# One-span compares, a rearranged first chain, and a reordered clearing and load of x in the sorting stage of a four-layer graph network

### What does this kernel compute?

```python
edge_index = jnp.stack([src, dst])
deg = jnp.maximum(jax.ops.segment_sum(jnp.ones(dst.shape, jnp.float32), dst, num_segments=1250), 1.0)
h = jnp.maximum(_layernorm(x, axis=-1), 0.0)
x = x + _L0_gnn_ref(h, src, dst, deg, ...)     # mean over neighbours, two linears, layer norm
h = jnp.maximum(_layernorm(x, axis=-1), 0.0)
x = x + _L1_gnn_ref(h, edge_index, edge_weight, ...)          # two weighted GCN convolutions
h = jnp.maximum(_layernorm(x, axis=-1), 0.0)
x = x + _L2_gnn_ref(h, edge_index, edge_attr_128, ...)        # messages of node and edge, GRU
h = jnp.maximum(_layernorm(x, axis=-1), 0.0)
x = x + _L3_gnn_ref(h, edge_weight1, ...)                     # weighted sum, linear
return x
```

### What does the change do?

- The compares `hot_part` are issued one span (128x510) at a time; before, one instruction took 4 to 8 spans. The prefix scan in `places` is issued as 11 scans of 168 columns each; before, it was one of 1848 columns, and the differences taken after it fall away.
- In the first chain the source compare is issued in two halves and the product that counts pairs follows in two halves; the first sums of spans come ahead of the wait for that product; the second sums come after the first batch is released; the two low parts of the node numbers are made out of two copies that ScalarE adds, instead of by masks and conversions.
- The batches and groups of summed spans between span 10 and span 30 are cut finer, and the product for the second order stands earlier among the folding products.
- x is loaded ahead of the third folded matrix's store. The first norms come ahead of the clearing of the adjacency, which is done in ten pieces, one with each tile's output of layer 0.

```diff
--- before.py
+++ after.py
@@ -181,8 +181,8 @@
         SIDE = P // NT
         FIRST_SPANS = 4
         O_PARTS = [0, FIRST_SPANS, 12, 20, 28, SPANS]
-        BATCHES = [0, 1, 2, FIRST_SPANS, 6, 10, 20, 30, SPANS]
-        SUMMED = [0, 1, 2, FIRST_SPANS, 6, 10, 15, 20, 25, 30, SPANS]
+        BATCHES = [0, 1, 2, FIRST_SPANS, 6, 10, 16, 22, 26, 30, SPANS]
+        SUMMED = [0, 1, 2, FIRST_SPANS, 6, 10, 13, 16, 19, 22, 26, 30, SPANS]
         HALF = P // 2
         scur = [0]
 
@@ -224,6 +224,7 @@
         same_place, same_tile = temp(SIDE), temp(NT)
         kept = temp(NT * SIDE).rearrange("p (s j) -> p s j", s=NT)
         by_row = temp(NT)
+        src_1, dst_1 = temp(J), temp(J)
         by_cell = temp(CELLS).rearrange("p (d s) -> p d s", d=NT)
         row_p = temp(1)
         wt_t, w1t_t = temp(J), temp(J)
@@ -232,7 +233,6 @@
         tri = temp(P)
         onesq = temp(P)
         ptot = temp(B2)
-        pcum = temp(B2)
         before = temp(B1)
         base_i = temp(B1, I32)
         base_t = temp(B1, I32)
@@ -348,6 +348,7 @@
         sums1_ready = sem("sums1_ready")
         cells_known, own_apart, own_equal, own_ready = sem("cells_known"), sem("own_apart"), sem("own_equal"), sem("own_ready")
         row_known, row_ready = sem("row_known"), sem("row_ready")
+        ends_raised = sem("ends_raised")
         tiles_hot, counts_summed = sem("tiles_hot"), sem("counts_summed")
         weights_copied = sem("weights_copied")
         base_ready = sem("base_ready")
@@ -536,14 +537,15 @@
             for k, v in enumerate((b0, gamma0, beta0)):
                 sp.dma_start(vec[:, k], v.rearrange("(a f) -> a f", a=1).to_broadcast([P, D])).then_inc(vec_loaded, 16)
             for gate in range(3):
+                if gate == 2:
+                    sp.wait_ge(sorted_all, 1)
+                    sp.wait_ge(x_free, 1)
+                    for t in range(NT):
+                        m = P if t + 1 < NT else LAST
+                        sp.dma_start(xs[0:m, t], x_in[t * P:t * P + m, :]).then_inc(xe_loaded[t], 16)
                 sp.wait_ge(act_read, A[("c", gate)] + 1)
                 sp.dma_start(wt_dram[f"m{gate}"], m_out.rearrange("p k f -> p (k f)")).then_inc(m_stored, 16)
                 sp.dma_start(c_dram[gate], c_out).then_inc(m_stored, 16)
-            sp.wait_ge(sorted_all, 1)
-            sp.wait_ge(x_free, 1)
-            for t in range(NT):
-                m = P if t + 1 < NT else LAST
-                sp.dma_start(xs[0:m, t], x_in[t * P:t * P + m, :]).then_inc(xe_loaded[t], 16)
 
             for t in range(1, NT + 2):
                 if t <= NT:
@@ -873,6 +875,9 @@
                 nc.scalar.activation(ap, ap, ACT.Sqrt).then_inc(root_ready, 1)
 
 
+            act.wait_ge(ends_loaded, 16 * 4)
+            nc.scalar.activation(src_1, srci, ACT.Copy, bias=1.0)
+            nc.scalar.activation(dst_1, dsti, ACT.Copy, bias=1.0).then_inc(ends_raised, 1)
             act.wait_ge(row_known, 1)
             nc.scalar.activation(row_of, iob_f[:, 0:SPANS].unsqueeze(2).to_broadcast([P, SPANS, P]), ACT.Abs,
                                  bias=row_p).then_inc(row_ready, 1)
@@ -1184,11 +1189,13 @@
 
                 groups = J // SIDE
                 b = to_dve("pairs")
-                pe.wait_ge(tiles_hot, 2)
                 dst_hots, src_hots = (a[:, 0:NT].rearrange("p b (k q) -> p q (b k)", q=groups) for a in (oh, cs))
-                for q in range(groups):
-                    ins = nc.tensor.matmul(b[0:NT * SIDE, 0:NT * SIDE], dst_hots[:, q], src_hots[:, q],
-                                           start=q == 0, stop=q == groups - 1)
+                for half in range(2):
+                    pe.wait_ge(tiles_hot, half + 2)
+                    c = slice(half * NT * SIDE // 2, (half + 1) * NT * SIDE // 2)
+                    for q in range(groups):
+                        ins = nc.tensor.matmul(b[0:NT * SIDE, c], dst_hots[:, q], src_hots[:, q, c],
+                                               start=q == 0, stop=q == groups - 1)
                 ins.then_inc(for_dve, 1)
 
             def count_spans(job, spans, last):
@@ -1238,13 +1245,15 @@
             rank_spans(4)
             turn_weights(4)
             rank_spans(5)
+            rank_spans(6)
             turn_weights(5)
-            rank_spans(6)
+            rank_spans(7)
             turn_weights(6)
-            rank_spans(7)
+            rank_spans(8)
             turn_weights(7)
+            rank_spans(9)
             turn_weights(8)
-            rank_spans(8)
+            rank_spans(10)
             turn_weights(9)
 
             def fold(gate, products):
@@ -1261,13 +1270,13 @@
             pe.wait_ge(b2_ready, 1)
             pe.wait_ge(act_read, wj[7])
             fold(0, range(0, 2))
-            rank_spans(9)
+            rank_spans(11)
             fold(0, range(2, 5))
-            fold(1, range(KT + 1))
-            fold(2, range(0, 2))
+            fold(1, range(0, 2))
             pe.wait_ge(totals_ready, 1)
             sort_products("prefix2", B2)
-            fold(2, range(2, KT + 1))
+            fold(1, range(2, KT + 1))
+            fold(2, range(KT + 1))
 
             pe.wait_ge(sorted_all, 1)
             b = to_dve("tables")
@@ -1575,15 +1584,18 @@
             vstt(cell_f[:, 0:J], dt_f, float(NT), st_f, ALU.mult, ALU.add).then_inc(cells_known, 1)
             vtt(oh, iob_f[:, 0:B2].unsqueeze(2).to_broadcast([P, B2, J]),
                 dt_f.unsqueeze(1).to_broadcast([P, B2, J]), ALU.is_equal).then_inc(tiles_hot, 1)
-            vtt(cs[:, 0:NT], iob_f[:, 0:NT].unsqueeze(2).to_broadcast([P, NT, J]),
-                st_f.unsqueeze(1).to_broadcast([P, NT, J]), ALU.is_equal).then_inc(tiles_hot, 1)
+            for half in (slice(0, NT // 2), slice(NT // 2, NT)):
+                vtt(cs[:, half], iob_f[:, half].unsqueeze(2).to_broadcast([P, NT // 2, J]),
+                    st_f.unsqueeze(1).to_broadcast([P, NT // 2, J]), ALU.is_equal).then_inc(tiles_hot, 1)
 
             def hot_part(q):
 
-                c = slice(SPAN * O_PARTS[q], min(SPAN * O_PARTS[q + 1], J))
-                n = c.stop - c.start
-                vtt(oh1[:, c], iob_f[:, 0:B1].unsqueeze(1).to_broadcast([P, n, B1]),
-                    cell_f[:, c].unsqueeze(2).to_broadcast([P, n, B1]), ALU.is_equal).then_inc(hot1_ready, 1)
+                for g in range(O_PARTS[q], O_PARTS[q + 1]):
+                    n = min(SPAN, J - SPAN * g)
+                    c = slice(SPAN * g, SPAN * g + n)
+                    ins = vtt(oh1[:, c], iob_f[:, 0:B1].unsqueeze(1).to_broadcast([P, n, B1]),
+                              cell_f[:, c].unsqueeze(2).to_broadcast([P, n, B1]), ALU.is_equal)
+                ins.then_inc(hot1_ready, 1)
 
             dve.wait_ge(cells_known, 1)
             hot_part(0)
@@ -1618,6 +1630,8 @@
                 nc.vector.tensor_copy(base_b[0:SPANS], base_i[0:SPANS]).then_inc(base_ready, 1)
 
             both = slice(0, NT * SIDE)
+            dve.wait_ge(hot1_ready, 1)
+            sum_spans(0)
             dve.wait_ge(for_dve, V["pairs"] + 1)
             vtt(kept[both], dve_bank("pairs")[both, 0:NT * SIDE].rearrange("p (s j) -> p s j", s=NT),
                 same_place[both].unsqueeze(1).to_broadcast([NT * SIDE, NT, SIDE]), ALU.mult).then_inc(dve_read, 1)
@@ -1626,8 +1640,6 @@
             vtt(by_cell[both], same_tile[both].unsqueeze(2).to_broadcast([NT * SIDE, NT, NT]),
                 by_row[both].unsqueeze(1).to_broadcast([NT * SIDE, NT, NT]), ALU.mult).then_inc(counts_summed, 1)
             sum_before("early")
-            dve.wait_ge(hot1_ready, 1)
-            sum_spans(0)
             dve.wait_ge(for_dve, V["total"] + 1)
             vts(cnti[:, 0:CELLS], dve_bank("total")[:, 0:CELLS], float(P - 1), None, ALU.add).then_inc(dve_read, 1)
             dve.wait_ge(dve_read, V["total"] + 1)
@@ -1636,13 +1648,9 @@
             link(nc.vector.tensor_tensor_scan(endp[:, 0:CELLS], nsup[:, 0:CELLS], nsup[:, 0:CELLS], 0.0, ALU.add, ALU.max))
             link(vtt(offs[:, 0:CELLS], endp[:, 0:CELLS], nsup[:, 0:CELLS], ALU.subtract))
             base_rows()
-            vts(t_i, srci, P - 1, None, ALU.bitwise_and)
-            vts(t_j, dsti, P - 1, None, ALU.bitwise_and)
-            sum_spans(1)
-            nc.vector.tensor_copy(st_f, t_i)
-            link(nc.vector.tensor_copy(dt_f, t_j))
-            vts(pay1[:, :, 0], st_f, 1.0, -1.0, ALU.add, ALU.mult)
-            link(vts(pay1[:, :, 1], dt_f, 1.0, None, ALU.add))
+            dve.wait_ge(ends_raised, 1)
+            vstt(pay1[:, :, 0], st_f, float(P), src_1, ALU.mult, ALU.subtract)
+            link(vstt(pay1[:, :, 1], dt_f, -float(P), dst_1, ALU.mult, ALU.add))
 
             def pick_spans(n):
 
@@ -1684,6 +1692,7 @@
                 link(vstt(sum_a[:, c], sum_a[:, c], float(CELL_CHUNKS + SPARE), sum_b[:, c], ALU.mult, ALU.add))
                 nc.vector.tensor_copy(idx1[:, c], sum_a[:, c]).then_inc(order_ready[0], 1)
                 if n == 0:
```

(33 more changed lines are left out.)

### What does the profiler show before the change?

One profiled execution on the slowest core, in us unless ns is written; L12 is line 12 of the kernel. 1 busy time (PEld: TensorE's weight loads), 2 busy tenths in 40 slices (PEclk: granted clock), 3 DMA queues, 4 the chain that ended last, 5 costly groups with the idle time before them and its releaser, 6 DMA issues.

```text
span 1332.9 us, 20259 instructions
## 1 busy us (share of the span) xinstructions
PE 1180.8 (89%) x4285; PEld 744.4 (56%) x4285; DVE 1017.0 (76%) x2140; ACT 586.2 (44%) x1465; POOL 723.4 (54%) x834
## 2 busy tenths in 40 slices
PE   3568559759999999999998899999999899998998
PEld 3343224334444444558876555555555688886787
DVE  8994675359999998642387689999999998888533
ACT  4231111157777721220011288888888733334211
POOL 5877777768888824676677266666766000000000
PEclk9888879979999999999999999999999999999999
DMA  5878402230000055333225677777777100002231
GB/s 165 282 261 285 157 10 81 73 118 29 18 21 25 12 207 173 113 122 126 82 83 171 207 228 245 231 239 230 239 241 216 38 1 0 1 1 91 79 99 38
DMA packets 89962, 167.89 MB, mean 126 GB/s; under 512 B 16396, under 2 KB 44942, under 8 KB 88116
## 3 DMA queue, kind: packets, MB, share of 16 engines
q1 hardware_dynamic: 62324, 102.69, 23.5%
q0 software_dynamic: 25440, 59.96, 14.5%
q10 hardware_dynamic: 2144, 4.59, 1.1%
HBM read 115.96 MB, written 51.23 MB: 125 GB/s over the span
## 4 chain that ended last, share of the span: by engine, by line
PE 62%; POOL 12%; issue 10%; DVE 8%; DMA 4%; DVEq 3%; ACT 1%; POOLq 0%; SPq 0%; ACTq 0%
PE pb L1421 11%; POOL cell_rows L751 9%; PE pb L1313 7%; PE pb L1321 6%; PE pb L1516 5%; PE pb L1489 4%; PE pb L1491 4%; PE pb L1490 4%; PE pb L1286 4%; PE pb L1435 3%; DMA cell_rows<-tiles,gidx 3%; PE pb L1437 2%; PE pb L1438 2%; PE pb L1164 2%; DVE arena L1851 2%
## 5 line engine op out<-in xcount | busy, mean ns | idle before, releaser
L801 POOL DMA_INDIRECT dst_rows<-ering,gidx x168 | 172.5, 1027 | 102.4 <-issue 75.8
L751 POOL DMA_INDIRECT cell_rows<-tiles,gidx x167 | 177.8, 1065 | 53.0 <-issue 42.9
L1421 PE MATMUL pb<-arena 128*128 128x512 f32 x368 | 188.9, 596 | 4.1 <-ACT arena L1031 4.1
L855 POOL DMA_INDIRECT arena<-p_rows,arena x96 | 99.4, 1036 | 68.3 <-issue 27.6
L2009 DVE TENSOR_TENSOR arena<-pb,arena 128x512 f32<-128x512 f32 x184 | 122.2, 683 | 6.8 <-DMA arena<-p_rows,arena 3.4
L916 ACT ACTIVATE arena<-iota,free 128x128 f32<-128x128 f32 x266 | 92.5, 395 | 66.4 <-PE pb L1286 39.4
L1286 PE MATMUL pb<-arena 128*128 128x384 f32 x268 | 96.7, 504 | 22.8 <-POOL arena L808 22.8
L855 POOL DMA_INDIRECT arena<-p_rows,ws x88 | 93.7, 1065 | 42.5 <-issue 24.9
L1437 PE MATMUL pb<-high,low 128*128 128x512 f32 x138 | 107.9, 782 | 1.9 <-DVE arena L2024 1.2
L1286 PE MATMUL pb<-tiles,arena 128*128 128x384 f32 x264 | 94.8, 502 | 14.9 <-DVE arena L1853 9.2
L2016 DVE SCALAR_TENSOR_TENSOR low<-arena,high 128x512 fp32r<-128x512 f32 x138 | 95.0, 689 | 12.9 <-ACT high L1038 11.5
(11 more groups left out here) (338 smaller groups left out, 2610.8 us busy)
## 6 DMA issues: line engine op xcount, KB each, us to landing
dst_rows<-ering SPq DMA_DIRECT2D x24, 511.5 KB, 14.4
ering<-in_edge_attr_dram SPq DMA_DIRECT2D x41, 256.0 KB
arena<-adj SPq DMA_DIRECT2D x10, 640.0 KB, 3.9
arena<-dst_rows SPq DMA_DIRECT2D x24, 264.0 KB, 4.3
arena<-wt_gru SPq DMA_DIRECT2D x48, 128.0 KB, 3.9
ws<-dst_rows SPq DMA_DIRECT2D x22, 264.0 KB, 4.1
arena<-in_x_dram SPq DMA_DIRECT2D x18, 256.0 KB, 7.7
arena<-in_L_gnn_W_hh_dram SPq DMA_DIRECT2D x3, 1024.0 KB, 9.3
```

Of the source, the lines that this page charges most:

```text
L751: nc.gpsimd.indirect_dma_start(cell_rows[:, :], bass.IndirectOffsetOnAxis(gidx[:, SPAN * a + k:SPAN * a + k + 1], 0), cring[:, a, k], None ...
L801: nc.gpsimd.indirect_dma_start(dst_rows[:, :], bass.IndirectOffsetOnAxis(gidx[:, k:k + 1], 0), ering[:, k, :], None).then_inc(e_scattered[ ...
L855: nc.gpsimd.indirect_dma_start(rows[:, k % GROUP, :], None, p_rows[:, :], bass.IndirectOffsetOnAxis(edge_rows(k).bitcast(I32)[:, 0, DE:DE ...
L1421: nc.tensor.matmul(e_bank(k)[:], erowT[:, k % 4], w1e_sb, start=True, stop=True).then_inc(edge_mm, 1)
```

### How fast was the old version?

| what | value |
|---|---|
| time, median of 3 runs | 1336.24 us (1335.96 to 1340.15) |
| the profiled execution's own time | 1334.63 us |
| its span in the trace | 1332.9 us |
| mean granted TensorE clock | 0.962 of full speed |
| busy: TensorE matmul / VectorE / GpSimd / ScalarE | 1180.8 / 1017.0 / 723.4 / 586.2 us |
| first scatter into `cell_rows` (L751) starts | 25.14 us |
| 167 such scatters | 177.8 us busy, mean 1065 ns, 53.0 us idle before them |
| last chain, share of its lines | PE 62%, POOL 12% (of it L751 9%), issue 10%, DVE 8%, DMA 4% |

### What was predicted before the run?

Up to 278 us GpSimd's 167 scatters were taken to set the end. Fifth span 6 us plus scan 2.5 us, less about 0.5 for short hold-ups, gave 8 us off: 1328.2 us, range 1322.5 to 1333.0.

### Did it help?

Run time stayed within half a per cent, down by 0.18%.

| | before | after |
|---|---|---|
| time, median of 20 runs each | 1339.4 us (1333.8 to 1342.5) | 1336.1 us (1333.6 to 1339.2) |
| ratio after/before, 95% interval | | 0.9982 [0.9973, 0.9990] |
| span of the profiled execution | 1332.9 us | 1333.0 us |
| scatters into `cell_rows`, 167 | 177.8 us busy, mean 1065 ns | 165.8 us busy, mean 993 ns |
| GpSimd's waits for scatters to land, ahead of a span's copy | 6.2 us | 10.0 us |

The change is worth 0.18% (0.10 to 0.27%), about 2.4 us by the ratio; the medians lie 3.3 us apart. One profiled execution of each can't show so little in its span, as single runs of either kernel differ by several us. It shows where the scatter stage moved.

What follows compares the result with a forecast made beforehand.

Steps and rivals of the forecast that it cites:

- Long compares hold scatters up: Sort stage: beside four compares of 16.08 us a scatter takes 4.00 us instead of about 0.97; 11 us lost.
- Only part comes back, as VectorE's release of the fifth span becomes the limit: GpSimd's fifth span: at most 8.5 us can be had; release put near 59 us, a gain of 6 us.
- the feared way to no gain: Compares and scatters hold each other up, VectorE's 30 compares stretch by 8 us: 1336 us; within 0.3% given 0.14.
- The first batch is out 2.3 us earlier: First chain: first batch out some 2.3 us earlier, but later turned weights on TensorE eat VectorE's lead.
- The split scan gives 2.5 us: Sort stage: the long scan of 4.01 us holds one scatter for 3.97 us, 3 us lost; splitting gives 2.5 us.
- The waits for landings during the zero stores keep their 6 us: GpSimd's scatter stage: waits for scatters to land during the zero stores stay at 6 us.
- The earlier x, the norms ahead of the clearing and the ten pieces are worth nothing: Layer 0: these are off the path, as VectorE waits 12.53 us for the sorted rows; worth nothing by themselves.
- All later work shifts with the read-back: After the sort stage: all later work hangs on the read-back of the sorted rows and should shift with it.

### Why was the prediction wrong?

It forecast 8 us less, 1328.2 us in a range of 1322.5 to 1333.0. Measured were 1336.1 us against 1339.4, a ratio of 0.9982 [0.9973, 0.9990], or about 2.4 us. Of the 7.9 us between forecast and measured time 3.2 are the starting point: the forecast was taken off 1336.24 us, the median of the three runs then known, and the median of 20 runs is 1339.4. The rest is the gain itself.

**The main cause.** Scatters of the sorted rows set the end of the first stage, and the change made them start earlier. But the stretch in which 24 zero stores of 511.5 KB and other transfers fill the DMA queues ended some 5 us later than before, and in it scatters land late. GpSimd was 8.9 us ahead of the kernel before at its 12th span of five scatters and 2.5 us ahead at its 15th; the rows were read back 2.2 us earlier. With the zero stores spread over a later stage and nothing else altered, the changed kernel's 15th span came 8.8 us earlier, its rows were read back 4.1 us earlier, and it took 1331.1 us. The same edit brought the kernel before 5.4 us at the 15th span. So the stores took 3.4 us more from the changed kernel than from the kernel before, which is about what its waits for landings grew by, 3.8 us. Some 2 us of the forecast's shortfall remain: with the stores spread in both kernels the lead shrank from 5.4 to 3.8 us between the 5th and the 10th span, beside the last weight loads. That these loads did it was not tested.

- *Long compares hold scatters up.* Right. A scatter beside compares of about 4 us took 4.00 us, one beside compares of about 0.6 us took 1.50 us, and the third span came 9.8 us earlier. The Trainium skill, page SBUF — State Buffer, section "SBUF: two separate sides", says that VectorE and GpSimd share one port pair under an exclusive lock, that a VectorE instruction with two SBUF inputs and a GpSimd instruction that reads SBUF keep each other out of it for a whole instruction, and that in its own probe a tensor_tensor did not hold up a DMA. The trace agrees with the lock: a compare has two SBUF inputs, a scatter takes its places from a tile in SBUF, and a scatter's 4.00 us matches the 4.02 us of one compare in the mean. For these scatters, unlike in that probe, the tensor_tensor did hold the DMA up, and the measurement decides. Length alone does not do it: beside a clear of 9.45 us, which has no input, scatters took 0.96 to 0.98 us.
- *Only part comes back, as VectorE's release of the fifth span becomes the limit.* Right, and close in size: release forecast near 59 us, measured 59.68, a gain of 5.4 us where 6 was forecast. The compares took 17.88 us in 30 pieces against 16.08 in four, 1.8 us more where 1.6 was forecast. They did not stretch by 8 us, which was the feared way to no gain.
- *The first batch is out 2.3 us earlier.* Wrong. It was out 0.2 us earlier. The product of pairs in halves took 6.29 us against 3.41: 28 matmuls of 60 columns cost nearly twice what 14 of 120 cost. The prediction had counted the halving as an earlier start and given it no price. It cost nothing that can be seen in the end: with the product in one piece the fifth span came 0.8 us earlier, the rows were read back no earlier (275.28 against 275.03 us), and the kernel took 1337.5 us.
- *The split scan gives 2.5 us.* Right in size, as far as one trace of each shows. With the zero stores spread in both kernels, the kernel before had a scatter of 3.83 us beside its long scan, and over that span the lead grew from 3.6 to 6.5 us. With the stores in place it grew by only 1.5 us there, from 7.4 to 8.9, as the changed kernel, already in the crowded stretch, waited 1.39 us for scatters to land. The split scan took 4.51 us against 4.01.
- *The waits for landings during the zero stores keep their 6 us.* This is the step that failed. They grew from 6.2 to 10.0 us. The prediction treated them as a fixed toll, but they are a stretch of time in which scatters run slower, and whoever arrives earlier spends longer in it. The stretch also began later: the last long issue of stores began at 86.36 us against 81.19. The one-span compares alone put it at 82.99 us, so most of the delay came with the other parts of the change. In the program's order the stores stand behind the weight loads, these behind the turned weights, and these, on TensorE, behind rank products that wait for VectorE; which of them carries the delay was not run by itself. TensorE's granted clock from 80 to 100 us was 0.74 against 0.91, but it is not shown to be a cause: with 29 idle clears in a later stage and the same sorting stage as before, it was 0.78 there, and the stores began at 81.49 us.
- *The earlier x, the norms ahead of the clearing and the ten pieces are worth nothing.* The traces agree, though this wasn't run by itself: VectorE, done earlier, waited 26.87 us for the sorted rows where it had waited 12.53 us, and the compares alone reach the whole change's time.
- *All later work shifts with the read-back.* Consistent between the two kernels, 2.2 us at the read-back and 2.4 us in the time, though a read-back repeats only to within 0.8 us. It isn't safe in general, as the next point shows.

**What carries the gain.** The one-span compares alone, put into the kernel before, read the rows back 3.2 us earlier. Yet that kernel took 1359.8 us, 20 us more than before, as VectorE waited 25.3 us in 13 pieces in the block-building loop, with 60 packets of instruction fetches instead of 29. With 37 idle clears ahead of the loop, which move it in the program, the same compares gave 1336.1 us, the time of the whole change (ratio to before 0.9984 [0.9964, 1.0004]). And with the long compares kept, 29 such clears alone made 1362.3 us, in one run, of 1339.2. Where the loop's instructions lie made that loss; the changed kernel, with 30 packets, doesn't have it.

**What stays open.** How much the change would be worth with no collision at all: between the two kernels with spread stores the medians differ by 5.7 us, the 15th spans by 5.9 us and the read-backs, after a later collision, by 2.7 us, in one trace of each. Open too is which part of the change delays the zero stores.

### What carries over to other kernels?

When a stage gets faster, ask what it will run into: a wait on a saturated transfer queue is not a constant but a stretch of time, and a lead is lost there unless the stretch moves too. Move bulk stores with a distant deadline out of the critical stage before shaving its chain, and look at what they meet in their new place. To learn what a lead of several us is worth, compare both kernels with the crowding removed, not the changed one alone. Splitting an instruction has a price for each engine (30 compares cost VectorE 1.8 us, a product in halves cost TensorE 2.9 us), and added instructions move every later loop: look at the instruction queue's packets and at waits for issue before blaming the edit.

### What did the runs show of the hardware?

Where a loop lies in VectorE's program can cost more than the edit under test. After 29 small instructions had been put ahead of the block-building loop, and nothing else, the kernel took 1362.3 us in one run against 1339.2; with 29 more compares ahead of it, it took 1359.8 us; with 66 more instructions, 1336.1 us. In the slow place VectorE waited 3.5 to 3.8 us six times, once at each jump back to the loop's head, and twice as many packets of instructions were fetched (59 or 60 against 29 to 31). The Trainium skill, page Runtime: NRT & Kernel Launch, section "Instruction fetch mechanics", says that instructions come in blocks of 256 of which two are held, and that a branch taken to outside them waits for a fetch. The runs agree with it: the long waits stand one turn of the loop apart, and the refetches are seen as packets. The borders of the blocks, and the number of the loop's instructions with its waits and register work, were not measured.

Scatters that GpSimd issues land late while the DMA queues are full: with a DMA share of 1.03 to 1.04 its waits ahead of a span's copy reached 3.8 us, where after 140 us they came to 0.3 us in all.
